# Early row loads, deferred pads and a reordered mix at the end of a two-of-eight expert kernel

### Which function is being tuned?

```python
def reference(x, ctx, Wr, Wg, Wu, Wd):        # x, ctx: (4, 512, 512); 8 experts of 512 hidden columns
    x = x + einsum('emk,enk->emn', quant_1x128(layernorm(x)), quant_128x128(ctx))   # fp8 grids, kept in f32
    n = layernorm(x)
    w, idx = top_k(softmax(n @ Wr), 2); w = w / sum(w)
    out = 0
    for i in range(8):
        w_i = sum(w * (idx == i))
        out = out + w_i * ((silu(n @ Wg[i]) * (n @ Wu[i])) @ Wd[i])
    return x + out
```

### Which lines change?

SyncE now pads and loads one more tile ahead on its own, stores the first result before that load, and only then writes the eight experts' pads, all of them itself (GpSimd wrote three before). The high fetches wait for their own token tile's rows, not for those of a pair, and the low counts are capped at all tiles but the last. VectorE does five low sums ahead of the last tile's work, then three high sums, the other low sums, and the other high sums. TensorE and ScalarE mix token tiles 1, 3, 11 and 13 where they mixed 1, 3, 5 and 7.

```diff
-PADS_BY_SP = 5
-MIXED_BY_PE = (1, 3, 5, 7)
+MIXED_BY_PE = (1, 3, 11, 13)
+LOW_AHEAD, HIGH_AHEAD = 5, 3
...
             load_rows(EARLY + 1)
-            for e in range(PADS_BY_SP):
-                pad_expert(sp, e)
-            store_result(0)
-            numbers = tile_numbers(sp)
-            sp.wait_ge(padded, 16 * (PADS_BY_SP + 1))
-            sp.wait_ge(padded_pool, 16 * (E - PADS_BY_SP))
+            pad_tile(EARLY + 2, own_padded[2])
+            store_result(0)
+            sp.wait_ge(own_padded[2], 16)
+            sp.wait_ge(rows_ready, EARLY + 2)
+            load_rows(EARLY + 2)
+
+            sp.wait_ge(rows_loaded, 16 * (EARLY + 3))
+            for e in range(E):
+                pad_expert(sp, e)
+            store_result(1)
+            numbers = tile_numbers(sp, EARLY + 2)
+            sp.wait_ge(padded, 16 * (E + 1))
...
-                with sp.Fori(0, NFULL - EARLY - 1) as i:
+                with sp.Fori(0, NFULL - EARLY - 2) as i:
...
-            pool.wait_ge(rows_loaded, 16 * (EARLY + 2))
-            for e in range(PADS_BY_SP, E):
-                pad_expert(pool, e, padded_pool)
...
-                    tiles = table_value(pool, T_ROWS + NT * which + PAIR * g + PAIR - 1, 1)
-                    wait_alone(pool, yt_stored, tiles * 16)
-                    for i in range(PAIR * g, PAIR * g + PAIR):
-                        fetch(i, which, buf(i), fetched[g])
+                    step = 1 if which else PAIR
+                    for i in range(PAIR * g, PAIR * g + PAIR, step):
+                        tiles = table_value(pool, T_ROWS + NT * which + i + step - 1, 1)
+                        wait_alone(pool, yt_stored, tiles * 16)
+                        for j in range(i, i + step):
+                            fetch(j, which, buf(j), fetched[g])
...
+                h.link(V.scalar_tensor_tensor(ps_upto[:, 0:NT], upto[:, E - 1:E].broadcast_to([P, NT]), -1.0,
+                                              ps_upto[:, 0:NT], ALU.add, ALU.min))
+                V.tensor_copy(tab[:, T_ROWS:T_ROWS + 2 * NT], ps_upto).then_inc(rows_known, 1)
...
-                with dve.Fori(2, NFULL - EARLY - 1) as i:
+                with dve.Fori(2, NFULL - EARLY - 2) as i:
                     tile(first + i, before_ + i)
+                for n in range(LOW_AHEAD):
+                    mix_low(n)
+                tile(first + (NFULL - EARLY - 2), before_ + (NFULL - EARLY - 2))
...
-            mix_low(mixed_by_dve[0])
-            for n, i in enumerate(mixed_by_dve):
-                if n + 1 < len(mixed_by_dve):
-                    mix_low(mixed_by_dve[n + 1])
-                mix_high(n, i)
+            for n in range(HIGH_AHEAD):
+                mix_high(n)
+            for n in range(LOW_AHEAD, len(mixed_by_dve)):
+                mix_low(n)
+            for n in range(HIGH_AHEAD, len(mixed_by_dve)):
+                mix_high(n)
```

More of the change, by code:

```diff
@@ L249, in xattn_moe @@
         early_cleared, early_shift = sem("early_cleared"), sem("early_shift")
-        counts_done, first_padded, second_padded = sem("counts_done"), sem("first_padded"), sem("second_padded")
-        padded_pool = sem("padded_pool")
+        counts_done, own_padded = sem("counts_done"), [sem(f"own_padded{i}") for i in range(3)]
         rows_known, dve_h = sem("rows_known"), sem("dve_h")
@@ L288, in table_value, with tile_numbers @@
             return eng.value_load(tab[0:1, column:column + 1], min_val=low, max_val=high)
-        def tile_numbers(eng):
+        def tile_numbers(eng, done=EARLY + 1):
             tiles_ = table_value(eng, T_TILES, NFULL)
@@ L297, in begin @@
                                           skip_runtime_bounds_check_because="no more than NTILE - NFULL tiles lie beyond NFULL")
-            first = [begin(b, EARLY + 1) for b in range(BITS + 1)]
-            return tiles_, first, [begin(b, EARLY) for b in range(BITS + 1)]
+            first = [begin(b, done) for b in range(BITS + 1)]
+            return tiles_, first, [begin(b, done - 1) for b in range(BITS + 1)]
         def tiles_of(eng, tile, always, tiles_, first, before_):
@@ L309, in tiles_of, with pad_expert @@
             always(first[BITS], before_[BITS])
-        def pad_expert(eng, e, done=padded):
+        def pad_expert(eng, e):
             pad = eng.value_load(tab[0:1, T_PAD + e:T_PAD + e + 1], min_val=0, max_val=ZROW - P)
-            eng.dma_start(grouped[ds(pad, P), :], zero[:, :]).then_inc(done, 16)
+            eng.dma_start(grouped[ds(pad, P), :], zero[:, :]).then_inc(padded, 16)
         block = ctx.enter_context(nc.Block())
@@ L369, in _ @@
             sp.wait_ge(table_ready, 1)
-            pad_tile(EARLY, first_padded)
+            pad_tile(EARLY, own_padded[0])
             for parity in scattered[2]:
                 sp.wait_ge(parity, 16 * (NT - EARLY_TILES))
-            sp.wait_ge(first_padded, 16)
+            sp.wait_ge(own_padded[0], 16)
             def load_rows(t):
@@ L384, in _ @@
             load_rows(EARLY)
-            pad_tile(EARLY + 1, second_padded)
+            pad_tile(EARLY + 1, own_padded[1])
             sp.wait_ge(results_cleared, 16)
-            sp.wait_ge(second_padded, 16)
+            sp.wait_ge(own_padded[1], 16)
             sp.wait_ge(rows_ready, EARLY + 1)
             load_rows(EARLY + 1)
-            for e in range(PADS_BY_SP):
+            pad_tile(EARLY + 2, own_padded[2])
[5 more added lines that the diff above has]
+            for e in range(E):
                 pad_expert(sp, e)
-            store_result(0)
-            numbers = tile_numbers(sp)
-            sp.wait_ge(padded, 16 * (PADS_BY_SP + 1))
-            sp.wait_ge(padded_pool, 16 * (E - PADS_BY_SP))
+            store_result(1)
+            numbers = tile_numbers(sp, EARLY + 2)
+            sp.wait_ge(padded, 16 * (E + 1))
             def rows_and_result(t, p):
@@ L1137, in rows_by_tile @@
             def rows_by_tile():
-                h = Chain(dve, dve_h, 4, 0)
+                h = Chain(dve, dve_h, 6, 0)
                 h.link(V.tensor_tensor(upto_tile.rearrange("p (c i) j -> p c i j", c=2),
@@ L1148, in rows_by_tile @@
                 h.link(V.tensor_reduce(ps_upto, upto_tile, AX_X, ALU.add))
-                V.tensor_tensor(tab[:, T_ROWS:T_ROWS + 2 * NT].rearrange("p (c i) -> p c i", c=2),
-                                ps_upto.rearrange("p (c i) -> p c i", c=2),
-                                upto[:, E - 3:E - 1].unsqueeze(2).broadcast_to([P, 2, NT]), ALU.add).then_inc(rows_known, 1)
+                h.link(V.tensor_tensor(ps_upto.rearrange("p (c i) -> p c i", c=2), ps_upto.rearrange("p (c i) -> p c i", c=2),
+                                       upto[:, E - 3:E - 1].unsqueeze(2).broadcast_to([P, 2, NT]), ALU.add))
+                h.link(V.scalar_tensor_tensor(ps_upto[:, 0:NT], upto[:, E - 1:E].broadcast_to([P, NT]), -1.0,
+                                              ps_upto[:, 0:NT], ALU.add, ALU.min))
+                V.tensor_copy(tab[:, T_ROWS:T_ROWS + 2 * NT], ps_upto).then_inc(rows_known, 1)
                 h.close()
@@ L1216, in always @@
                 weight_diagonals()
-                with dve.Fori(2, NFULL - EARLY - 1) as i:
+                with dve.Fori(2, NFULL - EARLY - 2) as i:
                     tile(first + i, before_ + i)
-            tile(EARLY, EARLY - 1)
-            tiles_of(dve, tile, always, *tile_numbers(dve))
+                for n in range(LOW_AHEAD):
+                    mix_low(n)
+                tile(first + (NFULL - EARLY - 2), before_ + (NFULL - EARLY - 2))
             def mix(buf, i, which, done):
@@ L1225, in mix, with mix_low, mix_high @@
                                        ALU.mult, ALU.add).then_inc(done, 1)
-            def mix_low(i):
+            def mix_low(n):
+                i = mixed_by_dve[n]
                 dve.wait_ge(fetched_low[i // PAIR], 16 * PAIR)
                 mix(low_of(i), i, 0, low_mixed)
-            def mix_high(n, i):
+            def mix_high(n):
+                i = mixed_by_dve[n]
                 dve.wait_ge(low_mixed, n + 1)
@@ L1234, in mix_high @@
                 mix(high_of(i), i, 1, row_ready)
-            mix_low(mixed_by_dve[0])
-            for n, i in enumerate(mixed_by_dve):
-                if n + 1 < len(mixed_by_dve):
-                    mix_low(mixed_by_dve[n + 1])
-                mix_high(n, i)
+            tile(EARLY, EARLY - 1)
+            tiles_of(dve, tile, always, *tile_numbers(dve))
+            for n in range(HIGH_AHEAD):
[4 more added lines that the diff above has]
+                mix_high(n)
         @block.tensor
```

### Where does the old version spend its time?

One profiled execution on the slowest core, in us unless ns is written; L12 is line 12 of the kernel. 1 busy time (PEld: TensorE's weight loads), 2 busy tenths in 40 slices (PEclk: granted clock), 3 DMA queues, 4 the chain that ended last, 5 costly groups with the idle time before them and its releaser, 6 DMA issues.

```text
span 508.1 us, 8473 instructions
## 1 busy us (share of the span) xinstructions
PE 458.7 (90%) x2153; PEld 348.8 (69%) x2154; DVE 237.0 (47%) x446; ACT 216.9 (43%) x446; POOL 232.4 (46%) x152
## 2 busy tenths in 40 slices
PE   2079997999989899999999999999999999999890
PEld 1055555556678678888888888888888888888640
DVE  6999999896977122243122122221221222212265
ACT  1597999883535133323223233232232332322310
POOL 1100000746761891971962860592682098524161
PEclk9999999997989989999999999999999999999997
DMA  8729500305565863443452452165165142754378
GB/s 296 284 70 376 176 0 2 152 18 208 191 240 162 315 226 124 143 156 124 157 163 106 145 193 78 60 204 169 42 217 156 42 145 74 218 178 137 117 262 298
DMA packets 32980, 81.60 MB, mean 161 GB/s; under 512 B 3840, under 2 KB 3840, under 8 KB 32960
## 3 DMA queue, kind: packets, MB, share of 16 engines
q0 software_dynamic: 11888, 42.88, 25.3%
q1 hardware_dynamic: 20496, 37.44, 22.0%
q10 hardware_dynamic: 576, 1.05, 0.5%
HBM read 51.81 MB, written 29.54 MB: 160 GB/s over the span
## 4 chain that ended last, share of the span: by engine, by line
PE 70%; DVE 15%; DMA 7%; issue 3%; ACT 1%; SPq 1%; POOLq 1%; POOL 1%; DVEq 0%; ACTq 0%
PE ps L1362 54%; PE ps L1295 7%; PE ps L1352 3%; PE ps L1395 3%; DMA grouped<-zero 2%; PE ps L1322 2%; DVE stats L882 2%; DVE xn L851 1%; DMA first_slot<-results,yrow_i 1%; DMA x<-in_x_dram 1%; DVE xn L853 1%; DMA rows<-grouped 1%; DVE cmaxp L829 1%; DVE x L901 1%; DVE slot_i L947 1%
## 5 line engine op out<-in xcount | busy, mean ns | idle before, releaser
L1362 PE MATMUL ps<-wsplit,rT 128*128 (+1 forms) x864 | 211.5, 400 | 0.4 <-DVE rT L967 0.4
L1362 PEld LDWEIGHTS ps<-wsplit,rT 128*128 128x128 f32 x864 | 160.4, 189 | 36.6 <-DVE rT L967 0.6
L1362 PE MATMUL ps<-wsplit,hT 128*128 (+1 forms) x432 | 111.1, 406 | 2.0 <-DVE hT L977 1.6
L448 POOL TENSOR_TENSOR wsplit<-wraw,wsplit 128x2048 fp32r<-128x2048 f32 x22 | 101.2, 4602 | 1.8
L1362 PEld LDWEIGHTS ps<-wsplit,hT 128*128 128x128 f32 x432 | 79.6, 191 | 18.9 <-issue 2.4
L973 DVE TENSOR_TENSOR hid<-ps,sg 128x512 f32<-128x512 f32 x36 | 24.9, 692 | 137.1 <-PE ps L1362 133.9
L446 POOL TENSOR_SCALAR wsplit<-wraw 128x2048 fp32r<-128x2048 f32 x22 | 42.2, 1920 | 100.1 <-PE ps L1362 92.1
L464 POOL DMA_INDIRECT grouped<-x,slot_i x32 | 34.7, 1086 | 86.1 <-DVE x L916 76.4
L977 DVE TENSOR_TENSOR hT<-ps,hT 128x512 fp32r<-128x512 f32 x36 | 24.9, 692 | 97.2 <-ACT hT L629 97.2
L1295 PE MATMUL ps<-cT,xT 128*128 128x512 f32 x128 | 63.5, 644 | 0.9 <-ACT xT L598 0.9
L620 ACT ACTIVATE rT<-ps 128x512 fp32r<-128x512 f32 x37 | 22.1, 598 | 90.5 <-PE ps L1352 90.5
(11 more groups left out here) (186 smaller groups left out, 457.1 us busy)
## 6 DMA issues: line engine op xcount, KB each, us to landing
rows<-grouped SPq DMA_DIRECT2D x37, 260.0 KB, 2.7
results<-yt SPq DMA_DIRECT2D x36, 256.0 KB, 2.7
wraw<-in_L_ffn_Wg_dram POOLq DMA_DIRECT2D x8, 1024.0 KB, 5.7
wraw<-in_L_ffn_Wu_dram POOLq DMA_DIRECT2D x8, 1024.0 KB, 5.9
wraw<-in_L_ffn_Wd_dram POOLq DMA_DIRECT2D x8, 1024.0 KB, 5.8
x<-in_x_dram SPq DMA_DIRECT2D x8, 512.0 KB, 9.1
results<-zero SPq DMA_DIRECT2D x1, 3840.0 KB, 15.6
out_dram<-x SPq DMA_DIRECT2D x12, 256.0 KB, 4.0
```

Of the source, the lines that this page charges most:

```text
L448: nc.gpsimd.tensor_tensor(low, wraw[:, stage, :, :], high.bitcast(F32), ALU.subtract).then_inc((w_split, w_first_two, w_ready)[m], 1)
L1362: last = nc.tensor.matmul(bank[:, :], xT_[:, xp, k, :], w(wp, k), start=(k == 0 and xp + wp == 0), stop=(k == KC - 1 and xp == 1))
```

### What were the times without the change?

| what | value |
|---|---|
| time before, median of 3 runs (lowest, highest) | 510.39 us (508.28, 510.44) |
| the profiled execution | 509.62 us, span 508.1 us |
| TensorE busy | 458.7 us, 90% |
| VectorE / ScalarE / GpSimd busy | 47% / 43% / 46% |
| chain of waits by engine | TensorE 70%, VectorE 15%, DMA 7% |
| VectorE's idle time ahead of the last tile's gate product (476.83 us) | 4.22 us |
| start of gate and up products of three tiles in a row | 160.53, 170.06, 184.01 us |
| DMA share, 490 to 494 us | 1.05, 406 GB/s |

### What was predicted before the run?

TensorE was taken to bound the expert tiles; from 510.4 us, 4.2 us at the start of the general tiles and 1.0 us behind the last tile were subtracted, giving 505.2 us, range 503.0 to 508.0.

### Faster or slower?

The edit cost 1.6% of the run time.

The changed kernel takes 517.96 us, the median of 4 runs (516.59 to 518.84), against 509.81 us of the kernel before (now the median of 4 runs too): a ratio of 1.0162 (95% interval 1.0126 to 1.0198). The forecast was 505.2 us. Ratios are taken from runs in the chip's faster state alone, and two of the medians further down, 515.43 and 514.13 us, include one slower run each. The profiled execution took 518.55 us and its span is 517.0 us, 8.9 us more than before.

The account below looks back on a forecast made before the run.

Parts of the forecast that it names:

- That load can be issued at about 163 us: Start of the general tiles: with its own pad first, SyncE's next row load, issued at 174.60 us before, goes at about 163 us.
- The eight pads from about 165.5 to 175 us: Start of the general tiles: eight pads at 1.17 us each take SyncE that long, under a tile's products.
- the load behind them should land near 181 us, some 3 us ahead of its need: Start of the general tiles: the row load behind the eight pads lands near 181 us, about 3 us early.
- Nearly all of the 4.2 us back: Start of the general tiles: 2.31 + 0.33 us of TensorE waits and 1.56 us of slower products are nearly all regained.
- the old wait: Start of the general tiles: TensorE's 2.31 us wait for normalised rows in the kernel before, counted among the gains.
- 1.0 us at the end: Behind the last tile: single-tile waits let one of six high fetches go ahead of the last store; one issue is 1.3 us.
- The five early sums: Ahead of the last tile: five low sums fit into VectorE's 4.22 us of idle time; counted as no gain.
- The way that the prediction named for a slower end: Late pads and store repeat the old stall, last fetches land 3 us later: about 513 us; slower by over 0.5%: 0.04.

### Why was the prediction wrong?

The main cause of the loss: TensorE waited 12.47 us for the rows of tile 5 (tiles are counted from 0), and the distance between two tiles' gate products, TensorE's 24 gate and up products of a tile, grew to 24.7 us from 9.25 us. The change puts the eight experts' pads, writes of 128 zero rows or 260 KB each, as a block between the row loads of tile 4 and tile 5. There was room for 7.7 us of them, but the next row load could go only 17.4 us after the first pad. Both sizes go back to GpSimd's 1 MB weight loads in flight beside the pads, as far as the one run that held them back shows: there the same took 12.1 us, with 13.9 us of room. With the order of pads and weight loads at the start put back alone, and the new end kept, the kernel took 508.64 us, against 517.96 us with both.

**"That load can be issued at about 163 us": failed.** The load is that of tile 4's rows, behind a pad of their own. That pad was issued at 160.08 us, so 163 us gives it some 3 us to land. Two other such pads landed after 2.06 and 2.32 us, but this one took 8.17 us, so the load went at 169.02 us. In the kernel before, GpSimd's second 1 MB weight load stood behind row loads and pads, at 167.10 us; taking the pads from GpSimd let it go at 158.71 us, right behind the first. Between 158 and 168 us the DMA engines were busy for a share of 0.86. With the second weight load held back until tile 4's rows had landed, the pad still took 6.78 us; with both weight loads held until all pads had landed, the row load followed the pad's issue after 3.1 us. So the weight loads stretched it, and one is nearly enough. The Trainium skill says, in "DMA: Bandwidth & Descriptors", section "Issuing engines are not separate DMA queues", that DMAs of different issuing engines run on the same 16 engines and interleave. The trace agrees in so far as SyncE's pad took 6.78 us beside one weight load of GpSimd and 8.17 us beside two.

The kernel before had already shown how late a pad can land there, and the prediction did not use it. In its chain of waits a quiet pad took 2.06 us, and the last of the eight, issued behind seven others and between weight loads at 158.45 and 167.10 us, took 6.07 us; the DMA engines' share was 0.97 from 160 to 166 us:

```profile
156.01 2.06 DMA grouped<-zero
...
166.50 6.07 DMA grouped<-zero
```

**The eight pads from about 165.5 to 175 us, and "the load behind them should land near 181 us, some 3 us ahead of its need": failed, and it is the step that turned the sign.** The load, that of tile 5's rows, landed at 195.66 us. SyncE's issue was sized well, 9.49 us against 9.4 us, but it started at 172.55 us, 7 us late, behind the late row load. Then the last pad landed 6.3 us after its issue and the row load 5.68 us after its own; weight loads, issued at 172.85, 180.91 and 188.82 us, were in flight again. With both weight loads held, the eight pads were through 10.4 us after the first was issued.

Where the wait comes from can be added up for each kernel, with terms read from its own trace (us), so this is a breakdown and no forecast. Room is the time from the first of the eight pads to the latest issue of the next row load: TensorE's next row transposes are due 5.67 us after the gate product starts, less 0.82 us for the normalisation and 2.8 us for an undisturbed load. The sum is the stretch from the first pad to the next row load, less the room, plus what the load took beyond 2.8 us:

| kernel | first pad to next row load | room | load beyond 2.8 us | sum | measured wait |
|---|---|---|---|---|---|
| before | 14.6 | 12.2 | 0.0 | 2.4 | 2.31 |
| after | 17.4 | 7.7 | 2.9 | 12.6 | 12.47 |
| start put back, new end kept | 14.8 | 11.9 | -0.1 | 2.8 | 2.74 |
| second weight load held | 18.6 | 9.6 | 0.9 | 9.9 | 9.89 |
| the same, three pads by GpSimd | 13.8 | 10.4 | 2.8 | 6.2 | 6.07 |
| tile 1's result stored ahead of the pads | 17.1 | 7.2 | 0.5 | 10.4 | 10.33 |
| both weight loads held | 12.1 | 13.9 | 4.9 | 3.1 | 2.94 |
| one more tile ahead | 17.6 | 10.2 | 0.0 | 7.4 | 7.23 |

Against the run with both weight loads held, the changed kernel has 6.2 us less room and a stretch that is 5.3 us longer. Without weight loads beside them the pads left 1.8 us to spare (12.1 us in 13.9 us of room); with a row load of 2.8 us, too, there would then have been no wait. That is an estimate from one run, in which the row load itself took 7.7 us beside the weight loads that had just been released. Holding the weights is no cure: the next gate product then waited 11.37 us for them, and the kernel took 524.38 us.

The kernel before also had pads that came late, but it began them right behind the load of tile 3's rows, with 12.2 us of room, from two engines. The change put a pad of 8.2 us and a row load of 2.8 us, one after the other, ahead of the block, and so took away the head start.

**"Nearly all of the 4.2 us back": the old wait did vanish**, but a wait five times as long came one tile later, and the stretch from tile 2's gate product to tile 5's took 10.5 us more than before in place of 4.2 us less. The long wait also cost more than its own length: TensorE was idle from 184.06 us, the granted clock of 190 to 194 us was 0.50, that is 1.2 GHz, and the first twelve products behind the wait took 5.25 us where they take 3.04 us.

**The late store of tile 1's result was a tempting rival and is out.** It goes out behind the eight pads, and ScalarE waited 13.60 us for it; with the store ahead of the pads that wait was 3.85 us, TensorE still waited 10.33 us for the rows, and the kernel took 516.64 us.

**"1.0 us at the end": not shown, and not by the way that was forecast.** From the last tile's gate product to the end it is 36.4 us, against 37.2 us before, but the seven traces with the new end range from 36.4 to 37.3 us. As a median the new end alone gave 1.2 us, with a ratio interval of 0.9951 to 1.0006 that includes no change. Five fetches did go out behind the last store in place of six, as forecast, but the last of them was issued 1.5 us later after that gate product, not one issue of 1.3 us earlier; its sum came sooner because it followed the issue by 4.7 us in place of 6.9 us. So far as these traces show, it is luck that the size came near. The five early sums (3.39 us) fitted into VectorE's idle time.

**The way that the prediction named for a slower end** had the right first half, pads that come late and stall the following tile, but gave that stall the length of the old one, 2.31 us, where it was 12.47 us; its second half, last fetches landing 3 us later, did not happen.

### What carries over to other kernels?

When transfers are put off from one prefetch to the next, work out the room there: from the first of them to the latest issue of the load that waits behind them. Take their landing times from a stretch in which the same other traffic is in flight, not from a quiet one: the same 260 KB pad landed after 2.06 us or after 8.17 us. And look at what a freed engine will send next; here taking three pads from GpSimd let a 1 MB load go 8 us sooner, into the way of the pad on the path.

### What else the runs showed of the hardware

GpSimd issued its last five fetches at 500.10, 503.04, 505.33, 507.03 and 508.31 us in the kernel after, with up to 1.99 us of "issue" between them, where the last six before went out over 6.7 us. The last fetch was issued 27.8 us after the last tile's gate product began, 1.5 us later than before (26.3 us), and yet its sum began 0.7 us earlier on that count (32.5 against 33.2 us). So at that end an earlier or later issue did not set the landing one for one. With the change GpSimd reads a count and waits ahead of each of these fetches, not of each pair; the four fetches before them, with the same reads, went out 1.33 us apart. Why the last five were spread was not tested.
